# The closing steps of the fourth block, placed at other groups of the head experts

**Profile.** How to read it: one execution, slowest core, us unless ns; L and a number is a source line. 1 busy time by engine, 2 the same in 40 slices (tenths; PEclk the granted TensorE clock), 3 DMA queues, 4 the chain that set the end, 5 groups by cost and what they waited for, 6 DMA issues and landing times. The chain is left out here.

```text
span 1472.9 us, 19209 instructions
## 1 busy us (share of the span) xinstructions
PE 1170.2 (79%) x6868; PEld 416.8 (28%) x6870; DVE 832.2 (56%) x1222; ACT 800.5 (54%) x1294; POOL 276.5 (19%) x320
## 2 busy tenths in 40 slices
PE   6986888884372662378889889999897889998897
PEld 4443122221372441122233222222221112222222
DVE  2544777770422123555767888778811665656655
ACT  3342477774000001124456566667586887778786
POOL 3000000000304114022123333215143010204100
PEclk9987799998665796657799999999998999999999
DMA  5673121211600431424252223223204935522550
GB/s 195 212 219 86 40 72 49 75 44 52 206 15 18 137 111 26 170 71 98 67 107 69 61 54 93 55 55 64 44 19 107 219 64 134 110 68 62 129 122 15
DMA packets 102616, 133.09 MB, mean 90 GB/s; under 512 B 25785, under 2 KB 84320, under 8 KB 98424
## 3 DMA queue, kind: packets, MB, share of 16 engines
q1 hardware_dynamic: 96696, 119.56, 31.7%
q0 software_dynamic: 5824, 12.30, 3.2%
HBM read 93.72 MB, written 40.51 MB: 91 GB/s over the span
## 5 line engine op out<-in xcount | busy, mean ns | idle before, releaser
L1754 ACT ACTIVATE t_prob<-t_s 128x512 f32<-128x512 f32 (+4 forms) x848 | 419.3, 564 | 202.3 <-PE t_s L1877 199.5
L1802 DVE TENSOR_REDUCE t_part_max<-t_m 128x2 f32<-128x1024 f32 (+3 forms) x448 | 440.2, 1030 | 139.3 <-PE t_m L1935 90.5
L2101 ACT ACTIVATE x_hm<-x_pu,x_b 128x1024 f32<-128x1024 f32 x256 | 271.3, 1111 | 58.6 <-PE x_pu L2154 58.6
L1895 PE MATMUL t_o<-t_prob,t_vo 128*32 128x512 f32 (+4 forms) x1696 | 215.9, 582 | 8.4 <-ACT t_prob L1754 5.1
L1877 PE MATMUL t_s<-q,k 98*128 98x512 bf16 (+8 forms) x592 | 171.6, 375 | 4.4 <-ACT t_prob L1754 4.1
L2154 PE MATMUL x_pu<-x_h,x_w 32*128 32x512 f32 x1024 | 150.6, 658 | 29.8 <-ACT x_hm L2101 26.6
L2126 DVE SCALAR_TENSOR_TENSOR x_we<-x_pe,x_b,x_wb 128x512 f32<-128x512 f32 x120 | 89.9, 749 | 113.5 <-PE x_pe L2165 113.2
L2165 PE MATMUL x_pe<-x_hm,x_w 128*32 128x512 f32 x1024 | 138.4, 613 | 7.0 <-DVE x_we L2126 5.7
L1935 PE MATMUL t_m<-k,q 48*128 48x512 bf16 (+4 forms) x640 | 112.0, 369 | 38.9 <-PEq L101 18.0
L2132 DVE TENSOR_TENSOR x_acc<-x_acc,x_we 128x512 f32<-128x512 f32 x120 | 94.3, 786 | 4.1
L1877 PE MATMUL t_s<-q,fast_k 99*128 99x512 bf16 (+3 forms) x256 | 79.6, 397 | 3.4 <-ACT t_prob L1754 3.2
(11 more groups left out here) (227 smaller groups left out, 1150.6 us busy)
## 6 DMA issues: line engine op xcount, KB each, us to landing
x_wb<-w_t SPq DMA_DIRECT2D x128, 256.0 KB, 11.8
sums<-t_osb SPq DMA_DIRECT2D x32, 256.0 KB, 2.3
q<-q_first SPq DMA_DIRECT2D x64, 96.0 KB, 2.3
q<-q_other SPq DMA_DIRECT2D x64, 96.0 KB, 2.3
k_other<-a_parts SPq DMA_DIRECT2D x12, 384.0 KB
f_w<-in_L_ffn_W SPq DMA_DIRECT2D x16, 256.0 KB, 3.4
a_mraw<-in_mask_Bx1xSxS_bk POOLq DMA_DIRECT2D x4, 800.5 KB, 6.6
k_first<-a_parts SPq DMA_DIRECT2D x12, 256.0 KB
```

Source lines behind the costliest of these rows:

```text
L1754: nc.scalar.activation(prob[w % path.pbufs][0:rows, h, c:], scores[r % RING][0:rows, c:], ACT.Exp, scale=DH ** -0.5).then_inc(s.ring_free, 1)
L1802: nc.vector.tensor_reduce(part_max[:, :, pair, t, part], mx[g % 2][:, :, 0:end - c], AXIS.X, ALU.max).then_inc(s.taken, 1)
L1895: last = nc.tensor.matmul(out[32 * head:32 * head + 32, c:], vo[path.turn[u] % 2][0:rows, kt, head, :], prob[w % path.pbufs][0:rows, h, c: ...
L2101: nc.scalar.activation(hm[n % HB][:], pu[n % RING][:], ACT.Gelu, bias=hw.b1[:, e:e + 1]).then_inc(active, 1)
```

**Old kernel.**

- median of 3 runs (lowest to highest): 1474.42 us (1471.33 to 1479.51)
- the profiled execution's own time, and its span: 1474.41 us, 1472.9 us
- PE busy: 1170.2 us (79%)
- DVE busy: 832.2 us (56%)
- ACT busy: 800.5 us (54%)
- POOL busy: 276.5 us (19%)
- head experts, from the first Gelu to the start of the last group's: 1128.79 to 1459.80 us
- Gelus (L2101): 256 of 1111 ns, 271.3 us

**Computes.**

```python
x = x + xattn1(layernorm(x), ctx, ...)        # 16 heads; softmax: sums divided by their denominators, @ Wo.T + bo
# head experts, on layernorm(x):
h = x @ Wm + bm
t = h.reshape(bs * L_ * H, HD)                # 8 heads of 32
logits = t @ expert_emb                       # 16 experts
w = softmax(logits)
topw, topi = top_k(w, 2)
hmid = gelu(einsum('td,edi->tei', t, W1) + b1)
eo = einsum('tei,eio->teo', hmid, W2) + b2
comb = (take(eo, topi) * topw).sum(axis=1)    # every expert is computed, then weighed by its gate
out = comb.reshape(bs, L_, d) @ Wo + bo
```

**Change tried.** The steps of block 3 get other groups. The order of the steps stays, as do their operations and sizes; the three other blocks, the attention and all before it are the same.

```diff
@@ group_steps
-    put(3, fetch=8, invert=13, keep=13, load=18, divide=26, out0=48, out1=50, stats0=49, stats1=51, mean=51, root=51,
-        norm=51, turn0=56, turn1=58, hidden0=60, hidden1=62, logits=77, exp=78, gates=91, send=92,
-        **{f"gate{n}": 79 + n // 2 for n in range(GATES)})
+    put(3, fetch=4, invert=8, keep=8, load=12, divide=18, out0=24, out1=26, stats0=25, stats1=27, mean=27, root=27,
+        norm=27, turn0=32, turn1=34, hidden0=42, hidden1=44, logits=49, exp=50, gates=76, send=77,
+        **{f"gate{n}": 51 + n for n in range(GATES)})
```

**After the run.** Slower: a run takes 0.6% more time than it did.

| | before | after |
|---|---|---|
| median of 20 runs | 1471.39 us | 1480.83 us |
| lowest to highest | 1466.18 to 1482.39 us | 1475.75 to 1492.88 us |
| profiled execution: time, span | 1474.41, 1472.9 us | 1477.18, 1475.7 us |
| first Gelu of the head experts to the end of the span | 344.1 us | 357.0 us |

The ratio is 1.006, 95% interval 1.0043 to 1.0077: 9.4 us slower, outside the range that was given. The part ahead of the first Gelu has the same code in both, and in the two profiled executions it happened to end 10 us earlier after the change (1118.7 against 1128.8 us).

What follows compares the result with a forecast made beforehand. The prediction took the head experts to run at the pace of Gelu and the matmuls refilling its PSUM, 2.38 us a group. Sum: 1474.4 + 1.0 - 1.2 - 1.0 = 1473.2, say 1473 us, range 1467 to 1480.

Steps and rivals of the forecast that it cites:

- with the same 8.7 us to the load and 17.9 us to the division: Block 3's way from inversion to division: starts 11.9 us earlier, keeps its length, leaving about 3 us of slack before PE.
- I charge 1 us for the chance of lateness: At block 3's first projection, group 23: PE might wait for the division; +1.0 us in the sum.
- The DMA share: DMA engines around the division: 77% busy with gates, and more so before; 1 us charged for possible lateness.
- this way to a slower kernel: Loads amid queued gates of blocks 0 and 1 take twice 15.5 us, PE stands some 12 us: 1486 us; slower, 0.09.
- The choice at one step a group: In block 3's choice of experts, DVE no longer waits for POOL between two steps; two idle stretches go: -1.2 us.
- I expect most of it again: -1 us: Idle of 4.17 us at group 95, after two POOL bias additions behind the send, mostly recurs near group 78: -1 us.

**Why the prediction was wrong.**

**The cause.** The change moved the first projection of block 3 to group 23, where PE arrives 57.5 us after the first Gelu of the head experts, but the division that it reads was done only at 65.8 us. PE does its work in order, so it stood 8.4 us, with everything behind it, and Gelu idled 11.33 us. With the projection moved six groups later, the steps behind it up to the choice three to nine groups later, and the loads left early the kernel took 1469.76 us, ratio 0.9985 to the kernel before (1473.95 us beside it); with the loads put back late and the projection left early it took 1481.53 us, ratio 1.006, the same as the whole change. The loss is that one wait, with the slow start of PE behind it.

**The step that failed: "with the same 8.7 us to the load and 17.9 us to the division".** The forecast moved the whole way from the inversion to the division forward by 12 us, kept its length, and found the division done some 3 us before PE comes to it. The inversion did come 12 us earlier, as forecast. The load did not keep its length: from the first load's issue to the division it took 29.2 us, not 17.9 us, and the way to the load 10.0 us, not 8.7 us. So the division was done 8.3 us after PE's arrival. The term of the sum for this was "I charge 1 us for the chance of lateness": + 1.0 us forecast, + 10.8 us measured. The loads are 1.05 MB. In the changed kernel they ran beside 4.38 MB of gates, and got 1.05 of the 5.47 MB that all queues moved in those 28 us. With the gates of block 1 held back until the division, the wait for the same loads, issued at the same point, fell from 26.8 to 6.9 us, and the kernel took 1468.95 us, ratio 0.998.

A sum that would have warned of it: SP issues 48 transfers of gates of 256 KB, 12.6 MB, and there is 1.05 MB of loads. At the some 215 GB/s that windows of 10 us show, 13.6 MB take 63 us. The transfers began about 3.5 us before the first Gelu, so the last of all lands near 60 us (an estimate), and the last load was measured at 63 us, whether the loads were issued at 34 us or at 45 us. The sum gives about the latest moment, and not the moment at which every load lands. The four loads of the changed kernel landed 14.7, 19.0, 23.5 and 27.3 us after their issue, one after the other while the gates still ran: the loads have 576 packets, and beside the gates some 27 of them moved in a us. That their end falls together with the end of the gates is chance. The same loads issued later kept POOL waiting only 15.5 us, since they had the engines nearly to themselves at the end (319 packets in 4 us). No run issued them earlier than 34 us; by these counts they would then have landed earlier, too.

By the Trainium skill, "DMA: Bandwidth & Descriptors", section "Queues, rings and completion order", each DMA engine takes turns between the queues it has work for, a whole packet at a time. The trace agrees as far as it shows: in stretches of 4 us in which both had work, from 42 to 62 us after the first Gelu, SP's queue moved 94 to 118 packets and POOL's 103 to 123. Whether a packet of the profile is one of that page isn't shown. SP's have 5.4 KB on average and POOL's 1.8 KB. Over the 28 us from the issue of the loads on, in the first 4 us of which no packet of POOL's queue moved, the shares of the engines' time were 78.1% and 19.4%.

**The reading that misled.** The DMA share was taken over 40 us, as 0.77, and charged with 1 us. In windows of 10 us it was full (1.02) until 1190 us and 0.03 after: a queue that is full and then empty, and not one with a quarter to spare. The forecast did name this way to a slower kernel, the loads twice as long amid the gates and PE standing some 12 us, and gave 0.09 to a kernel slower by over 0.5%. It is what happened: POOL waited 26.8 us for the loads instead of 15.5 us, 1.7 times as long, PE stood 8.4 us, and Gelu idled 11.33 us. The mechanism was seen, and left out of the sum.

**The choice at one step a group: right.** The nineteen small steps that choose two experts got one group each instead of two to a group. -1.2 us was forecast for two idle stretches of Gelu among them (0.69 and 0.56 us over the pace of 0.26 us). Both are gone.

**The bias additions: "I expect most of it again: -1 us", mis-sized by the whole 1 us and more.** Two of POOL's additions of the output bias still follow the send of the gates with no gap between them, 4.68 us, and Gelu idled 4.40 us after them (4.17 us before): +0.2 us. It repeats in each kernel here, 4.1 to 4.7 us, and isn't chance.

**The sum in the trace.** From the first Gelu to that of the last group the kernel after takes 8.8 us more (339.8 against 331.0 us). Over the groups of the projection (24 to 27) Gelu idled 13.8 us above its pace of 0.26 us, against 3.0 us for the same projection before: +10.8 us. Of these 8.4 us are PE's wait and 2.3 us its slow matmuls right behind it. -1.1 us come from the choice and what follows the exponential, -0.5 us from the two gaps behind the old division, where a bias addition no longer follows at once, and the rest are a few tenths. 8.8 us stand beside 9.4 us in the medians. The profiled execution loses another 4.1 us at the very end, 3.6 of them where the last two projections took 3.80 and 3.77 us instead of 2.01 and 1.98 us, at a granted clock of 0.63 from 1460 to 1470 us. In three of the four kernels of the experiments the first of the two was slow too (3.46 to 3.68 us) and in one neither, so it isn't put down to the change; why it happens wasn't tried.

**What to carry to other kernels.**

Before a step that waits for a DMA is moved closer to its consumer, read the DMA share in windows no wider than the slack that is left, and where it is full, don't price the transfer by its duration in the old trace. The bytes of all queues in flight over the measured rate give about the latest moment at which it lands; the packets that its own queue moves beside the others say whether it can land sooner. Issuing the loads 11 us earlier into busy DMA engines brought nothing here (division done at 65.5 to 66.1 us in five kernels); holding back transfers that are wanted much later brought it forward by 20 us. In an engine that works in order, a slack of 3 us was too little for a wait of uncertain length: with the projection six groups later the loss was gone.

**What the runs showed of the hardware.**

**One DVE addition of 5.09 us.** DVE's timeline in the changed kernel, around the two bias additions of POOL that ran from 1334.18 to 1338.86 us:

```profile
1331.89 0.69 DVE L2132 TENSOR_TENSOR x_acc<-x_acc,x_we 128x512 f32<-128x512 f32 x1
1332.50 0.68 DVE L1280 COPY w_wT<-x_po 128x512 f32<-128x512 f32 x1
1333.54 0.75 DVE L2126 SCALAR_TENSOR_TENSOR x_we<-x_pe,x_b,x_wb 128x512 f32<-128x512 f32 x1 [0.36 <-PE x_pe L2165]
1334.33 5.09 DVE L2132 TENSOR_TENSOR x_acc<-x_acc,x_we 128x512 f32<-128x512 f32 x1
1339.34 0.74 DVE L2126 SCALAR_TENSOR_TENSOR x_we<-x_pe,x_b,x_wb 128x512 f32<-128x512 f32 x1
```

The addition, 0.69 us where POOL is idle, ends only after both of POOL's have ended; beside a single bias addition of 2.36 us it takes 2.29 us. By the Trainium skill, "SBUF — State Buffer", section "SBUF: two separate sides", DVE and GpSimd share a pair of SBUF ports as an exclusive lock, and a DVE operation with two inputs in SBUF is held up by a GpSimd operation that reads there. The trace agrees. Whether DVE gets in between two operations of POOL that follow with no gap differs. Between the two bias additions it did not, in any of the six kernels (5.09 or 5.10 us). Between the division and the bias addition in the kernel before it did:

```profile
1192.36 2.46 DVE L2132 TENSOR_TENSOR x_acc<-x_acc,x_we 128x512 f32<-128x512 f32 x1
```

```profile
1194.24 2.81 POOL L2081 TENSOR_TENSOR x<-x,x_bo 128x1024 f32<-128x1024 f32 x1
```

DVE's addition ended 0.54 us after the division (1191.92 to 1194.28 us), and the bias addition took 2.81 us instead of 2.36 us. What makes the difference wasn't tried. A single bias addition was absorbed by the slack of DVE; the two in a row cost some 4 us in every kernel here.

**Loads of 1.05 MB.** The four transfers of POOL's queue landed 14.7, 19.0, 23.5 and 27.3 us after their issue beside the full queue of SP, and 5.7 to 7.4 us after it with that queue nearly empty.

**A stall of PE costs more than its length.** PE stood from 1176.2 to 1184.6 us. The granted clock was 1.00 until 1179 us, 0.50 (the lower of its two levels, 1.2 GHz) from 1180 to 1189 us, PE at work again for the last 4 us of that, and 1.00 from 1190 us on. In this stretch four matmuls of the projection took 2.04 us, the next eight up 2.09 us and eight down 1.51 us, instead of 1.13, 1.14 and 1.07 us: 2.3 us on top of the wait of 8.4 us. Together that is the +10.8 us of Gelu to within 0.1 us.
